# Gate and up indices loaded as int16 by converting transfers from GpSimd, and compared with a number per partition

### What is the reference?

```python
def _ssm_forward(hidden_states, z, ...):        # L=512, 512 channels, DS=16 states
    x = einsum('ed,bld->bel', in_proj_w, hidden_states)
    u = silu(causal_conv4(x) + conv_b)
    ...                                         # delta, B, C from u
    # 16 states per channel, over time:
    state = state * exp(delta_t * A) + delta_t * u_t * B_t
    y_t = sum_n state[n] * C_t[n]
    return transpose((y + D * u) * silu(z))

def _ghost_linear(x, idx, lut):                 # idx int32, 0..15; lut of 16 floats
    return einsum('bsh,oh->bso', x, lut[idx])

x = x + _ssm_forward(ctx, layernorm(x), ...)
n = layernorm(x)
h = silu(_ghost_linear(n, gate_idx, lut)) * _ghost_linear(n, up_idx, lut)   # 512 -> 1376
x = x + _ghost_linear(h, down_idx, lut)                                     # 1376 -> 512
```

### Which lines change?

Transfers issued by GpSimd now convert the int32 indices to int16 on their way, straight into `idx_s`, which holds six tiles; the int32 staging tile and ScalarE's casts are removed. The 8 is no longer taken off the indices: each plane compares with a per-partition number instead, in `qv`: q on the lower 64 partitions, q + 8 on the upper. GpSimd issues tiles 0 and 1 first of all, fills `qv` and issues tiles 2 to 5 once the constants are there, and the others after its products in the scan steps. SyncE no longer loads indices, and its load of `x_own` waits for planes of the tile before the last two.

```diff
+    IDX = 6
...
-            idx_in = sb("idx_in", [P, 2, KG * P], I32, stack=decoding)
-            idx_s = sb("idx_s", [P, 2, KG * P], I16, stack=decoding)
+            idx_s = sb("idx_s", [P, IDX, KG * P], I16, stack=decoding)
+            qv = sb("qv", [P, PLANES], stack=decoding)
...
         @block.sync
-            load_idx(0)
-            load_idx(1)
-            load_idx(2)
-            load_idx(3)
...
-                    for s in range(SCAN_STEPS[(g - 2) * GRP], SCAN_STEPS[(g - 1) * GRP]):
-                        if s + 2 < NH:
-                            load_idx(s + 2)
...
-            sp.wait_ge(S["idx_cast"], NH)
+            sp.wait_ge(S["planes_ready"], PLANES * (NH - 2))
...
         @block.gpsimd
+            def load_idx(s):
+                if s >= IDX:
+                    pool.wait_ge(S["planes_ready"], PLANES * (s - IDX + 1))
+                w = KG * rows(s // 2)
+                pool.dma_start(idx_s[:, s % IDX, 0:w], idx_gu[:, gu_col(s):gu_col(s) + w])\
+                    .then_inc(idx_loaded[s % IDX], 16)
+
+            load_idx(0)
+            load_idx(1)
...
             pool.wait_ge(S["consts_loaded"], 16)
+            for q in range(PLANES):
+                pool.tensor_scalar(qv[:, q:q + 1], below, -1.0, float(q), ALU.mult, ALU.add)\
+                    .then_inc(S["qv_ready"], 1)
+            for s in range(2, IDX):
+                load_idx(s)
...
             for n in range(1, DS):
                 state(n)
+                for s in range(SCAN_STEPS[n - 2] if n > 1 else 0, SCAN_STEPS[n - 1]):
+                    if s + IDX < NH:
+                        load_idx(s + IDX)
...
-            def cast(s):
-                act.wait_ge(idx_loaded[s % 2], 16 * (s // 2 + 1))
-                if s >= 2:
-                    act.wait_ge(S["planes_ready"], (s - 1) * PLANES)
-                w = KG * rows(s // 2)
-                act.activation(idx_s[:, s % 2, 0:w], idx_in[:, s % 2, 0:w], ACT.Identity, bias=below)\
-                    .then_inc(S["idx_cast"], 1)
...
             def planes(s):
                 w = KG * rows(s // 2)
-                dve.wait_ge(S["idx_cast"], s + 1)
+                if s == 0:
+                    dve.wait_ge(S["qv_ready"], PLANES)
+                dve.wait_ge(idx_loaded[s % IDX], 16 * (s // IDX + 1))
                 if s >= 2:
                     dve.wait_ge(S["unit_ready"], unit_no(s - 1))
                 for q in range(PLANES):
-                    dve.tensor_scalar(plane[:, s % 2, q, 0:w], idx_s[:, s % 2, 0:w], float(q), None,
+                    dve.tensor_scalar(plane[:, s % 2, q, 0:w], idx_s[:, s % IDX, 0:w], qv[:, q:q + 1], None,
                                       ALU.is_equal).then_inc(S["planes_ready"], 1)
```

More of the change, by code:

```diff
@@ L171, in mamba_ffn @@
             lnt_ready delta_ready du_ready ctt_ready ct_ready ud_ready ud_copied zstat zpow zn_ready ztanh_ready
-            gz_ready gzt_ready gz_copied b_stored idx_cast planes_ready unit_ready unit_copied db_done dec_done scan_done
+            gz_ready gzt_ready gz_copied b_stored qv_ready planes_ready unit_ready unit_copied db_done dec_done scan_done
             ht_ready accd_done x1_ready fin_stat npow xn_ready xnt_ready xhi_ready
@@ L177, in mamba_ffn @@
         S = {name: sem(name) for name in names}
-        idx_loaded = [sem(f"idx_loaded{i}") for i in range(2)]
+        idx_loaded = [sem(f"idx_loaded{i}") for i in range(IDX)]
         conv_step = [sem(f"conv_step{i}") for i in range(2)]
@@ L214, in _ @@
         def _(sp):
-            def load_idx(s):
-                if s >= 2:
-                    sp.wait_ge(S["idx_cast"], s - 1)
-                w = KG * rows(s // 2)
-                sp.dma_start(idx_in[:, s % 2, 0:w], idx_gu[:, gu_col(s):gu_col(s) + w]).then_inc(idx_loaded[s % 2], 16)
             sp.dma_start(ctx_sb[:], ctx_t.rearrange("(k p) l -> p k l", p=P)).then_inc(S["ctx_loaded"], 16)
@@ L245, in _ @@
                     .then_inc(b_loaded[g % 2], 16)
-            for s in range(SCAN_STEPS[DS - 2 * GRP], NH - 2):
-                load_idx(s + 2)
-            sp.wait_ge(S["idx_cast"], NH)
+            sp.wait_ge(S["planes_ready"], PLANES * (NH - 2))
             sp.dma_start(out_sb[:], x_own.rearrange("(c p) h -> p c h", p=P)).then_inc(S["x_loaded"], 16)
@@ L360, in _ @@
             act.wait_ge(S["consts_loaded"], 16)
-            cast(0)
             act.wait_ge(S["vec_loaded"], 64)
@@ L366, in _ @@
             act.mul(neg_a[:], neg_a[:], -1.0).then_inc(S["setup_act"], 1)
-            cast(1)
             for et in U_ORDER:
@@ L399, in _ @@
                 copy_units(s)
-                cast(s + 2)
             act.wait_ge(S["ud_ready"], TT)
```

### Where does the old version spend its time?

One profiled execution on the slowest core, in us unless ns is written; L12 is line 12 of the kernel. 1 busy time (PEld: TensorE's weight loads), 2 busy tenths in 40 slices (PEclk: granted clock), 3 DMA queues, 4 the chain that ended last, 5 costly groups with the idle time before them and its releaser, 6 DMA issues.

```text
span 302.8 us, 3188 instructions; the slowest of 8 cores (298.6 to 302.8 us)
## 1 busy us (share of the span) xinstructions
PE 219.1 (72%) x1006; PEld 116.0 (38%) x1006; DVE 277.3 (92%) x486; ACT 166.0 (55%) x266; POOL 155.0 (51%) x78
## 2 busy tenths in 40 slices
PE   6599982497896788686876868630996599967445
PEld 2243331242343333332333423320885356845211
DVE  0597998999999999999999999998959999999992
ACT  0247798325467418662745574284737656666720
POOL 0000522354155524455442555025789999999920
PEclk9599897569599899789997997965699769997957
DMA  5914059702216143711624030200000000000001
GB/s 147 276 36 139 7 93 182 263 0 69 69 32 188 60 139 84 195 18 51 208 70 141 5 100 0 69 1 0 3 0 2 0 0 2 0 1 2 1 0 69
DMA packets 9633, 20.62 MB, mean 68 GB/s; under 512 B 3952, under 2 KB 4080, under 8 KB 9488
## 3 DMA queue, kind: packets, MB, share of 16 engines
q1 hardware_dynamic: 6544, 18.78, 20.3%
q0 software_dynamic: 144, 1.44, 2.9%
q10 hardware_dynamic: 2928, 0.19, 0.7%
HBM read 21.29 MB, written 0.56 MB: 72 GB/s over the span
## 4 chain that ended last, share of the span: by engine, by line
DVE 65%; issue 16%; PE 6%; POOL 5%; ACT 3%; DMA 3%; DVEq 0%; SPq 0%; POOLq 0%; ACTq 0%
DVE h L603 18%; DVE plane L533 17%; DVE pair L654 12%; DVE acc_d L614 7%; POOL pair L301 4%; PE bank L756 3%; DMA win_sb<-in_win_t 3%; DVE bits L642 2%; POOL wd_lo L306 1%; PE bank L863 1%; DVE h_lo L675 1%; DVE q_gate L666 1%; PE bank L764 1%; DVE v_half L574 1%; ACT v_half L376 1%
## 5 line engine op out<-in xcount | busy, mean ns | idle before, releaser
L287 POOL TENSOR_TENSOR h<-du,b_rows 128x2048 f32<-128x2048 f32 x15 | 67.8, 4521 | 81.3 <-DVE plane L533 70.2
L745 PE MATMUL bank<-plane,table 128*128 128x512 f16 (+1 forms) x352 | 94.7, 417 | 10.8 <-ACT w_gu L337 10.8
L354 ACT ACTIVATE bank<-delta,neg_a 128x512 f32<-128x512 f32 x64 | 41.8, 688 | 68.0 <-DVE h L603 68.0
L301 POOL TENSOR_SCALAR pair<-bit,lut_d,lut_s 128x512 f32<-128x512 int16 x34 | 65.9, 1947 | 13.7 <-DVE bit L633 11.6
L603 DVE TENSOR_TENSOR_SCAN h<-bank,h 128x512 f32<-128x512 f32 x64 | 72.7, 1189 | 0.0
L745 PEld LDWEIGHTS bank<-plane,table 128*128 128x128 f16 x352 | 36.4, 107 | 63.6 <-DVE plane L533 20.1
L533 DVE TENSOR_SCALAR plane<-idx_s 128x1024 f16<-128x1024 int16 (+1 forms) x176 | 58.9, 401 | 0.0
L654 DVE COPY_PREDICATED pair<-bits,pair 128x2048 f32<-128x2048 int16 (+2 forms) x33 | 53.3, 1615 | 3.9 <-ACT pair L435 3.3
L811 PE MATMUL bank<-consts,h 128*128 128x128 f32 x128 | 28.0, 330 | 23.8 <-DVE h L603 23.3
L849 PE MATMUL bank<-xt_hi,w_gu 128*128 128x256 f16 (+1 forms) x176 | 42.3, 287 | 2.3 <-DVE q_gate L669 2.3
L435 ACT ACTIVATE pair<-bit,lut_s,lut_d 128x512 f32<-128x512 int16 x54 | 39.5, 805 | 5.7 <-POOL wd_lo L306 4.9
(11 more groups left out here) (107 smaller groups left out, 202.9 us busy)
## 6 DMA issues: line engine op xcount, KB each, us to landing
idx_in<-in_idx_gu SPq DMA_DIRECT2D x20, 512.0 KB, 4.5
b_rows<-b_scratch SPq DMA_DIRECT2D x8, 512.0 KB, 6.0
idx_d<-in_idx_dn POOLq DMA_DIRECT2D x1, 1408.0 KB, 16.4
xg_sb<-in_x_gate SPq DMA_DIRECT2D x1, 1024.0 KB, 11.6
idx_in<-in_idx_gu SPq DMA_DIRECT2D x2, 384.0 KB, 3.6
ctx_sb<-in_ctx_t SPq DMA_DIRECT2D x1, 512.0 KB, 5.8
win_sb<-in_win_t SPq DMA_DIRECT2D x1, 512.0 KB, 9.4
out_sb<-in_x_own SPq DMA_DIRECT2D x1, 512.0 KB, 3.4
```

What stands on the lines that cost most here:

```text
L287: pool.tensor_tensor(h[:, n % HSLOTS], du[:], b_rows[:, g % 2, n % GRP:n % GRP + 1, :].to_broadcast([P, ET, L]), ALU.mult).then_inc(S["db_ ...
L301: pool.tensor_scalar(pair[:, j % 2, k, :], bit0[:, j % 2, :], lut_d[:, k:k + 1], lut_all[:, 2 * k:2 * k + 1], ALU.mult, ALU.add).then_inc( ...
L354: act.activation(decay_bank(n, et)[:], delta[:, et, :], ACT.Exp, scale=neg_a[:, et, n:n + 1]).then_inc(S["dec_done"], 1)
L745: m = pe.matmul(bank[DEC_BANK[k % 3]][:, 0:w], table[:, q, :], plane[:, s % 2, q, c:c + w], start=(q == 0), stop=(q == PLANES - 1))
```

### How long did it take before?

| | |
|---|---|
| median of 3 runs | 305.1 us (304.59 to 305.7) |
| profiled execution | 304.6 us |
| its span | 302.8 us (cores 298.6 to 302.8) |
| chain that ended last | DVE 65%, issue 16%, PE 6%, POOL 5%, ACT 3%, DMA 3% |
| busy, whole span | DVE 277.3, PE 219.1, ACT 166.0, POOL 155.0 us |
| busy, 56 to 222 us (the scan steps) | DVE 164.19, PE 121.89, ACT 91.84, POOL 77.24 of 166.00 us |
| busy, 0 to 30 us | DVE 17.52, PE 24.37, ACT 11.08, POOL 0.81 of 30.00 us |

### What happened to the run time?

Change in run time: +4.2%.

The changed kernel takes 317.62 us (median of 4 runs, 317.06 to 320.05) against 305.4 us for the kernel before (4 runs, 304.59 to 305.91): 12.2 us slower, a ratio of 1.0416 with a 95% interval of 1.0354 to 1.0478. The forecast of 315 us, 309 to 320, held.

A forecast was written before the change was run, and what follows sets the result against it. The prediction took VectorE to set the pace in the scan steps, busy 164.19 of 166.00 us. It summed 305.1 + 10 - 1.2 + 1.3 to about 315 us, 8 times in 10 between 309 and 320.

The forecast's parts named there:

- The step on which the forecast stood: Scan-step plane comparisons on VectorE: reading the number from a tile costs 55 to 60 ns, times 176 about 10 us.
- few tens of ns: Part of the gap between short VectorE instructions (0.07 and 0.16 us) put down to 4 against 64 elements.
- The step that carried the price to the end time: Scan steps: the comparisons have no idle time ahead, so nearly all of the about 10 us falls on VectorE's path.
- taking the casts from ScalarE buys nothing in the scans: Scan steps: ScalarE is busy only 91.84 of 166.00 us, so removing its casts gains nothing by itself.
- The worse case: Plane comparisons on VectorE: they lose their rate, which the table rows cannot show; no size or separate chance given.
- The case for the other side: Operand read hides behind the preceding comparison, transfers delay nothing, closed wait leaves 304 us; faster by over 0.3%: 0.10.
- The small prologue terms: Prologue: minus 1.2 us from VectorE's closed wait for the gate's tanh, against 1 to 2 us from delayed loads.
- The gain: Prologue: two casts ahead of the gate's tanh go, closing VectorE's 1.23 us wait for it; minus 1.2 us.
- The loss: Prologue: the first two index tiles move beside the input weights TensorE awaits, a delay of 1 to 2 us.
- The sum of gain and loss: Prologue: minus 1.2 us and plus 1.3 us in the forecast's sum.
- A slip: Prologue transfers: the first two index tiles, taken as 1 MB, hold all 16 transfer engines about 6 us.

### Why was the prediction right?

The main cause of the loss is the comparison's number. Read from a tile, one value for each partition, it costs VectorE some 60 ns more in every one of 176 plane comparisons (the comparisons of indices with 0 to 7 that decode the weights), on an engine that has no idle time there. With this one thing put into the kernel before, and nothing else, it took 315.28 us and not 305.14: 10.1 of the 12.2 us. VectorE's time in the comparisons went from 59 to 69.6 us in it.

The step on which the forecast stood was right, and so was its size: 55 to 60 ns for the operand, times 176 about 10 us; 10.1 us were measured. That it came so close is partly luck. The price was read off short instructions, one with its numbers inside that is followed after 0.07 us and one that reads a number per partition and is followed after 0.16 us; these differ in their elements too (4 and 64), and the "few tens of ns" taken off for the elements stand in no row. A cleaner pair was in the same trace of the kernel before, one element each. L506 has its number in the instruction, L507 reads it per partition, and they differ by 57 ns:

```profile
L507 DVE TENSOR_SCALAR sc<-lut_i 128x1 f32<-128x1 f32 x1 | 0.2, 204 | 0.0
...
L506 DVE TENSOR_SCALAR sc<-lut_i 128x1 f32<-128x1 f32 x1 | 0.1, 147 | 0.0
```

The step that carried the price to the end time held as well: nothing waits between the planes and the scans, and the stretch of the scans grew by 9.67 us on a core where its 160 comparisons grew by 9.7 us.

That taking the casts from ScalarE buys nothing in the scans was right. With the new transfers and the numbers back in the instructions, ScalarE was busy 144 us in place of 166, and the scan stretch lasted 152.69 us against 152.67 before.

The worse case, that the comparison loses its rate per element, did not come: 768 and 1024 elements became dearer by 56 and 61 ns, about the same, so the rate is as before. The case for the other side, that the read of the operand hides behind the comparison in front, did not come either.

The small prologue terms were wrong, both of them; that they are small and their errors partly cancel kept the time in the range, which is luck. The gain was put at 1.2 us, the length of VectorE's wait for the gate's tanh. But that wait did not set the time: from VectorE's first input product to the first scan every core took 7.88 us before, whether the wait was 1.2 or 2.7 us, because VectorE's gate operation ended about 1.1 us behind GpSimd's product each time. On six of the eight cores the changed kernel starts the gate operation ahead of that product; there it fell from 4.44 to 1.22 us (core 0), and the stretch from 7.88 to 3.35 us, 4.5 us less. On the other two, 4 and 6, the wait shrank to 0.3 to 0.5 us, GpSimd came first, the operation took 5.2 to 5.4 us and the stretch 7.88 us: nothing was won. So the shorter wait paid only where it let VectorE come first: 4.5 us on six cores, 3.4 us in the mean over all eight.

The loss was put at 1 to 2 us, by index tiles that delay TensorE's input weights. The weights landed 0.9 us later in the mean over the cores (9.2 us after their issue, 8.3 before). What cost more was a small load, `a_log`, for which ScalarE now waits 4.9 to 8.2 us. On every core VectorE's first input product starts 25.6 to 25.7 us after ScalarE begins with `a_log`, plus VectorE's own wait for `b_rows` where it has one (1.0 to 2.2 us on cores 0, 2, 5 and 7). ScalarE begins with it 6.2 us later in the mean (26.1 and not 19.9 us), the product 5.8 us later: 3.2 us on core 1, 6.7 us on core 0. The lut, for which VectorE waits 1.0 to 2.2 us (at most 0.9 before), comes late too, but that fixed distance leaves it no part in the delay. The 5.8 us less the 3.4 us won are the 2.4 us by which the first scan starts later.

The sum of gain and loss was forecast as about nothing; the new transfers with the numbers back in the instructions took 307.39 us, 2.25 us more than before. A slip lies in the forecast's working too: it reckoned the first two index tiles at 1 MB, the size that is read, with the queue's time per MB, but the queue counts what is written, 256 KB a tile, so that by its own numbers they hold all 16 transfer engines for about 3 us, not 6.

With the first two index tiles issued only when the constants had arrived, the changed kernel took 315.35 us, and ScalarE waited for `a_log` on three cores and no longer on eight. So part of the prologue's loss is theirs. What the next four converting tiles add there was not tried, and stays open.

### What carries over to other kernels?

On an engine that sets the pace, the fixed price of an instruction counts as much as its elements: before a constant is moved from the instruction to a tile, find two neighbouring instructions in the trace that differ in just that, and multiply by the count. Work taken from an engine with idle time pays only where another engine waits for it, and a wait that closes is worth its length only if nothing else holds the instruction behind it: here it was worth 0 or 4.5 us, by which of two engines came first. Index tiles moved to the front of this prologue were paid by a small load of 32 KB, and not by the large one whose wait the profile showed: follow each load that the moved one can delay to the instruction that waits for it.

### What did the runs show that was not expected?

Two operations that take 1.22 and 4.50 us when they come first, VectorE's gate operation and GpSimd's product, do not share: whichever starts first runs at that price, and the other is held. Before, GpSimd's product began at 50.36 us on core 0 and ended at 54.86; VectorE's operation, begun at 51.49, ended at 55.93, 1.07 us after it. After, VectorE's began first and took 1.22 us, and GpSimd's product took 5.42 us and not 4.50. The Trainium skill, SBUF — State Buffer, section "Who interferes with whom", says that a VectorE instruction with two SBUF inputs contends with a GpSimd instruction that reads SBUF, that the ports they share are locked exclusively, and that the order of issue decides who blocks. These rows agree, in both orders.

The converting transfers halve what is written of the index tiles, but save the transfer engines nothing that the traces show. The queue that GpSimd feeds (index tiles and down indices, both converted) took 14.7% of 16 engines' 315.3 us for 7.08 MB, about 105 us of engine time for each MB written; the plain queue before held 20.3% of 302.8 us for 18.78 MB in the page's account, about 52 us for each MB. Half the bytes at twice the time for each make, as an estimate from these two means, about the same cost for an index tile. The two queues together held 70.7 us of all 16 engines before and 72.3 us after, in the mean over the cores.
